# Attention projections with heads of 16: f32 matmuls exchanged for three products of rounded f32r pieces

### Which function is being tuned?

```python
x = x + _L0_attn_ref(_layernorm(x), Wq, Wk, Wv, Wo)                  # heads of 16, causal
x = x + _L0_xattn_ref(_layernorm(x), ctx_1024, ctx_1024, mask, ...)  # heads of 16, keys masked
x = x + _L0_ffn_ref(_layernorm(x), ...)                              # 64 experts
x = x + _L1_attn_ref(_layernorm(x), Wq, bq, ...)                     # heads of 16, causal, rotary
x = x + _L1_xattn_ref(_layernorm(x), fside, fside, ...)              # heads of 64
x = x + _L1_ffn_ref(_layernorm(x), ...)

# each attention, per sequence:
q, k, v = heads(z @ Wq.T + bq), heads(src @ Wk.T + bk), heads(src @ Wv.T + bv)
y = softmax(mask(q @ k.T / 4)) @ v
out = y @ Wo.T + bo
```

### What does the change do?

The projections Q1, K1, V1 and OUT are no longer four f32 matmuls of 128x256 into their bank but twelve f32r matmuls of the same shape: for each of the four, the left operand's rest by the rounded weight, the rounded left operand by the weight's rest, and rounded by rounded. For that, every operand is there twice, as rounded piece 0 and as rest, piece 1.

- `zT` and `yT`: ScalarE's copy out of the bank now rounds into piece 0 (`round_out`) and no longer frees the bank; VectorE then subtracts piece 0 from the bank into piece 1 (`take_rest`) and frees it. In VectorE's order the rest of Z stands between the values and the maxima of pair 3, that of YT between the maxima of pairs 5 and 6.
- the weights: at the phase start ScalarE rounds all four, and GpSimd subtracts (`split_weights`), after its clearing and ahead of its first step. The tensor engine waits for each at its first use.
- the context in the cross attention: first thing in a step, ScalarE rounds (`round_source`) and GpSimd subtracts (`split_source`), for the sequence whose keys are made in that step. K1 waits for this, and SyncE loads the next context into the buffer when it is done, where it waited for V1 before.

```diff
+        zT = [sb(f"zT{p}", [P, DC, S], F32R) for p in range(2)]
+        split = {key: [sb(f"{key}_{p}", [P, DC, D], F32R) for p in range(2)] for key in ("wq", "wk", "wv", "wo")}
...
-                            sp.wait_ge(a_ready[V1 % 2], made(pair * 2 + u - 1, V1))
+                            sp.wait_ge(src_split, pair * 2 + u + 1)
                             load_src(pair * 2 + u + 2, u)
...
+                def split_weights():
+                    for i, (key, w) in enumerate((("wq", wq), ("wk", wk), ("wv", wv), ("wo", wo))):
+                        pool.wait_ge(w_rounded, i + 1)
+                        pool.tensor_tensor(split[key][1][:, :, :], w[:, :, :], split[key][0][:, :, :].bitcast(F32), ALU.subtract).then_inc(w_split, 1)
+
+                def split_source(b, u):
+                    if exists(b):
+                        pool.wait_ge(src_rounded, b + 1)
+                        pool.tensor_tensor(src_of[u][1][:, :, :], srcT[u][:, :, :], src_of[u][0][:, :, :].bitcast(F32), ALU.subtract).then_inc(src_split, 1)
...
+                split_weights()
+
                 def step(b, u):
+                    if c.keymask:
+                        split_source(b + 2, u)
                     inverse_deviation(b + 3)
...
+                def take_rest(step, use, pieces, rounded):
+                    b = step + OF[use]
+                    if exists(b):
+                        dve.wait_ge(rounded, b + 1)
+                    rows = a_bank(step, use)
+                    if rows is not None:
+                        dve.tensor_tensor(pieces[1][:, :, :], rows[:, :].rearrange("p (g q) -> p g q", q=S), pieces[0][:, :, :].bitcast(F32), ALU.subtract).then_inc(a_free[use % 2], 1)
...
                     take_rows(b, V1, bv, v[1 - u])
+                    take_rest(b, Z, zT, z_rounded)
                     maxima(b + 1, 3)
...
                     maxima(b + 1, 5)
+                    take_rest(b, YT, yT, y_rounded)
                     maxima(b + 1, 6)
...
+                def round_out(step, use, pieces, rounded):
+                    if exists(step + OF[use]):
+                        act.wait_ge(a_ready[use % 2], made(step, use))
+                        act.activation(pieces[0][:, :, :], a_ps[use % 2][:, :].rearrange("p (g q) -> p g q", q=S), ACT.Copy).then_inc(rounded, 1)
+
+                def round_source(b, u):
+                    if exists(b):
+                        act.wait_ge(src_in[u], src_count(b, u))
+                        if not (isinstance(b, int) and b < 2):
+                            act.wait_ge(a_ready[V1 % 2], made(b - 3, V1))
+                        act.activation(src_of[u][0][:, :, :], srcT[u][:, :, :], ACT.Copy).then_inc(src_rounded, 1)
+
+                act.wait_ge(loaded, 16 * len(loads))
+                for key, w in (("wq", wq), ("wk", wk), ("wv", wv), ("wo", wo)):
+                    act.activation(split[key][0][:, :, :], w[:, :, :], ACT.Copy).then_inc(w_rounded, 1)
+
                 def step(b, u):
+                    if c.keymask:
+                        round_source(b + 2, u)
...
-                    copy_out(b, Z, zT[:, :, :])
+                    round_out(b, Z, zT, z_rounded)
...
-                    copy_out(b, YT, yT[:, :, :])
+                    round_out(b, YT, yT, y_rounded)
...
+                        if isinstance(b, int) and b == 0:
+                            pe.wait_ge(w_split, {Q1: 1, K1: 2, V1: 3}[use])
                         if c.keymask and use == K1:
-                            pe.wait_ge(src_in[u], src_count(b, u))
+                            pe.wait_ge(src_split, b + 1)
...
-                                e = pe.matmul(to[:, t * D:(t + 1) * D], xT[:, cc, t * P:(t + 1) * P], w[:, cc, :], start=cc == 0, stop=cc == DC - 1)
+                                for x_piece, w_piece in ((1, 0), (0, 1), (0, 0)):
+                                    e = pe.matmul(to[:, t * D:(t + 1) * D], xT[x_piece][:, cc, t * P:(t + 1) * P], w[w_piece][:, cc, :],
+                                                  start=cc == 0 and x_piece == 1, stop=cc == DC - 1 and x_piece + w_piece == 0, skip_group_check=True)
```

More of the change, by code:

```diff
@@ L660, in narrow_attention_phase @@
             srcT = [sb(f"srcT{i}", [P, DC, S]) for i in range(2)]
+            src_of = [[sb(f"srcT{i}_{p}", [P, DC, S], F32R) for p in range(2)] for i in range(2)]
             loads += [(mask_i, "mask")]
@@ L668, in narrow_attention_phase @@
         z = [sb(f"z{i}", [P, TT, D]) for i in range(2)]
-        zT = sb("zT", [P, DC, S])
+        zT = [sb(f"zT{p}", [P, DC, S], F32R) for p in range(2)]
+        split = {key: [sb(f"{key}_{p}", [P, DC, D], F32R) for p in range(2)] for key in ("wq", "wk", "wv", "wo")}
         if c.rope:
@@ L688, in narrow_attention_phase @@
         yn = sb("yn", [P, TT, D])
-        yT = sb("yT", [P, DC, S])
+        yT = [sb(f"yT{p}", [P, DC, S], F32R) for p in range(2)]
         loaded = sem("loaded")
@@ L704, in narrow_attention_phase @@
         tick = sem("tick")
+        w_rounded = sem("w_rounded")
+        w_split = sem("w_split")
+        z_rounded = sem("z_rounded")
+        y_rounded = sem("y_rounded")
+        src_rounded = sem("src_rounded")
+        src_split = sem("src_split")
         if c.rope:
@@ L745, in over_steps, with src_count @@
                 step(b, b % 2)
+        def src_count(b, u):
+            return (b // 2 + 1) * 16 if isinstance(b, int) else (b - u) * 8 + 16
         def t_heads(g):
@@ L996, in _ @@
             def _(act):
-                act.wait_ge(loaded, 16 * len(loads))
                 def exps(b, g):
@@ L1130, in use_bank @@
                     if use == OUT:
+                        if isinstance(b, int) and b == 0:
+                            pe.wait_ge(w_split, 4)
                         pe.wait_ge(a_free[YT % 2], emptied(step, YT))
@@ L1141, in use_bank @@
                     elif use in (Q1, K1, V1, OUT):
-                        w = {Q1: wq, K1: wk, V1: wv, OUT: wo}[use]
+                        w = split[{Q1: "wq", K1: "wk", V1: "wv", OUT: "wo"}[use]]
                         xT = yT if use == OUT else zT
                         if c.keymask and use in (K1, V1):
-                            xT = srcT[u if use == K1 else 1 - u]
+                            xT = src_of[u if use == K1 else 1 - u]
                         for t in range(TT):
                             for cc in range(DC):
-                                e = pe.matmul(to[:, t * D:(t + 1) * D], xT[:, cc, t * P:(t + 1) * P], w[:, cc, :], start=cc == 0, stop=cc == DC - 1)
+                                for x_piece, w_piece in ((1, 0), (0, 1), (0, 0)):
+                                    e = pe.matmul(to[:, t * D:(t + 1) * D], xT[x_piece][:, cc, t * P:(t + 1) * P], w[w_piece][:, cc, :],
+                                                  start=cc == 0 and x_piece == 1, stop=cc == DC - 1 and x_piece + w_piece == 0, skip_group_check=True)
                     elif use in (Q2A, Q2B, K2A, K2B):
@@ L1173, in use_bank @@
                     e.then_inc(a_ready[k], 1)
-                def src_count(b, u):
-                    return (b // 2 + 1) * 16 if isinstance(b, int) else (b - u) * 8 + 16
                 def step(b, u):
```

### What does the profiler show before the change?

How to read it: one execution, slowest core, us unless ns; L and a number is a source line. 1 busy time by engine, 2 the same in 40 slices (tenths; PEclk the granted TensorE clock), 3 DMA queues, 4 the chain that set the end, 5 groups by cost and what they waited for, 6 DMA issues and landing times. The chain is left out here.

```text
span 4677.9 us, 94332 instructions
## 1 busy us (share of the span) xinstructions
PE 4122.6 (88%) x32104; PEld 3174.0 (68%) x32104; DVE 2486.3 (53%) x5893; ACT 1834.3 (39%) x3775; POOL 2134.5 (46%) x2316
## 2 busy tenths in 40 slices
PE   6999799965699998599969997999999998499991
PEld 5787566643278887499957774666666665399991
DVE  4554366548945543355545553555555554855542
ACT  2444255534023332233324443555555553155550
POOL 1110122112066665476545443666666664256665
PEclk9999799977799999799979998999999998599995
DMA  1000000000079999798800003433333331165653
GB/s 51 0 0 1 24 12 9 7 20 22 14 237 299 298 297 242 208 302 296 283 27 1 0 1 109 105 93 80 104 103 87 86 103 33 73 221 216 224 184 112
DMA packets 290095, 536.30 MB, mean 115 GB/s; under 512 B 35824, under 2 KB 132080, under 8 KB 278896
## 3 DMA queue, kind: packets, MB, share of 16 engines
q1 hardware_dynamic: 149232, 336.43, 20.6%
q0 software_dynamic: 107264, 136.38, 13.1%
q10 hardware_dynamic: 33408, 60.83, 3.4%
HBM read 376.23 MB, written 140.51 MB: 110 GB/s over the span
## 5 line engine op out<-in xcount | busy, mean ns | idle before, releaser
L1699 POOL DMA_INDIRECT L_ffn_xin<-zs,L_ffn_listed x464 | 508.4, 1096 | 421.1 <-PE L_ffn_bank L1723 194.2
L398 POOL TENSOR_TENSOR L_xattn_p<-L_xattn_p,L_xattn_rsum 128x1024 f32<-128x1024 f32 x256 | 484.7, 1893 | 271.4 <-DVE L_xattn_rsum L466 269.0
L433 DVE TENSOR_REDUCE L_xattn_negmax<-L_xattn_scores 128x2 f32<-128x1024 f32 x256 | 313.0, 1223 | 380.7 <-PE L_xattn_scores L540 380.6
L1729 PE MATMUL L_ffn_bank<-L_ffn_xT,L_ffn_w 128*128 128x256 f32 x1536 | 375.7, 389 | 34.9 <-DMA L_ffn_w<-in_L_ffn_w 16.9
L2032 POOL DMA_INDIRECT L_ffn_back<-ys,L_ffn_slots x320 | 316.6, 989 | 173.6 <-issue 71.6
L1003 ACT ACTIVATE L_attn_pT<-L_attn_bank 128x384 f32<-128x384 f32 x512 | 223.3, 488 | 384.6 <-PE L_attn_bank L1092 384.6
L491 ACT ACTIVATE L_xattn_p<-L_xattn_scores,L_xattn_negmax 128x512 f32<-128x512 f32 x512 | 346.6, 687 | 16.8 <-DVE L_xattn_negmax L433 16.1
L1792 ACT ACTIVATE L_ffn_xT<-L_ffn_bank 128x512 f32<-128x512 f32 (+1 forms) x232 | 137.9, 594 | 540.8 <-DVE L_ffn_yo L1942 360.6
L1729 PEld LDWEIGHTS L_ffn_bank<-L_ffn_xT,L_ffn_w 128*128 128x128 f32 x1536 | 282.6, 194 | 73.3 <-issue 28.1
L537 PE MATMUL L_xattn_scores<-L_xattn_kT,L_xattn_qT 64*128 64x512 f32 x1024 | 290.5, 644 | 13.9 <-ACT L_xattn_p L491 12.0
L902 DVE TENSOR_REDUCE L_attn_negmax<-L_attn_bank 128x1 f32<-128x128 f32 x512 | 146.3, 286 | 269.2 <-PE L_attn_bank L1092 269.2
(11 more groups left out here) (331 smaller groups left out, 11022.2 us busy)
## 6 DMA issues: line engine op xcount, KB each, us to landing
L_ffn_w<-in_L_ffn_w SPq DMA_DIRECT2D x80, 1024.0 KB, 5.2
L_ffn_w<-in_L_ffn_w SPq DMA_DIRECT2D x192, 384.0 KB, 5.2
ys<-L_ffn_yo ACTq DMA_DIRECT2D x232, 256.0 KB, 4.9
kv<-kv_k_row SPq DMA_DIRECT2D x128, 256.0 KB, 3.8
kv<-kv_v_row SPq DMA_DIRECT2D x128, 256.0 KB, 3.8
L_xattn_mask<-in_L_xattn_mask POOLq DMA_DIRECT2D x256, 128.0 KB, 2.6
L_xattn_kT<-kv SPq DMA_DIRECT2D x16, 2048.0 KB, 10.0
L_xattn_v<-kv SPq DMA_DIRECT2D x16, 2048.0 KB, 15.2
```

The lines of the kernel that those rows point to most:

```text
L398: pool.tensor_tensor(p[:, s % 4, :, :], p[:, s % 4, :, :], rsum[:, s % 2, :, None].to_broadcast([P, 2, c.keys]), ALU.mult).then_inc(n_read ...
L433: dve.tensor_reduce(negmax[:, s % 2, :], s_ps[s % 2][:, :, :], AX.X, ALU.max, negate=True).then_inc(m_ready, 1)
L1699: pool.indirect_dma_start(xin[j % U][:, t, :], None, zs, bass.IndirectOffsetOnAxis(ap=listed[:, 2 * j + t:2 * j + t + 1], axis=0)).then_in ...
L1729: return pe.matmul(out, a[0], b[0], start=first, stop=last)
```

### How long did it take before?

| | |
|---|---|
| time, median of three runs | 4670.85 us (4669.63 to 4676.36) |
| profiled execution: its time, its span | 4679.62 us, 4677.9 us |
| busy: PE, PEld, DVE, ACT, POOL | 88, 68, 53, 39, 46% of the span |
| mean granted clock of the tensor engine | 0.925 of full speed |

### Did it help?

Faster: a run takes 0.73% less time than it did.

The changed kernel takes 4634.5 us (median of six runs, 4626.5 to 4643.0) beside 4669.2 us before (six runs): the ratio is 0.9927, with a 95% interval from 0.991 to 0.9943. That is 34.7 us less, where some 30 less was forecast. The profiled execution took 4626.5 us. It was the fastest of the six, and that of before, 4679.6, was above all six of before, so the 53 us between the two traces are more than the change gave. I therefore compare the traces by phase. The length of a phase is read from GpSimd's first clearing in it to VectorE's last addition to x.

What follows compares the result with a forecast made beforehand. TensorE was taken to bound the middle steps, engine chains the phase starts. Bank savings of 59.5 us, less waits 2.2, 4.2 and 1, K2A 9 and starts 13.3, gave 30 us off 4670.85: 4641 us, range 4618 to 4668.

Steps and rivals of the forecast that it cites:

- The saving of a bank: Each of 192 projection banks goes from 1.73 to 1.42 us, saving 0.31 us; 59.5 us in all.
- The pace: Each f32r product in a projection bank takes 0.118 us at full clock.
- rival 1: f32r products take 0.109 us, so a projection bank saves 0.42 us; 21 us more, 4620 us; chance 0.08.
- rival 3: Weight loads bound projection banks, twelve taking 2.24 us, 0.51 more than today; kernel slower, 4790 us; chance 0.06.
- The waits for the rest: TensorE waits 0.07 us before causal queries, 0.26 in cross attention, 0.04 at M0; costs 2.2, 4.2 and 1 us.
- Rival 2: VectorE's new chain is longer, costing TensorE 0.2 to 0.4 us at some 90 places; about 20 us, 4661 us; chance 0.16.
- K2A: Key transposes in the last narrow attention, set by GpSimd 12.12 us after the query bank; 9 us of saving lost.
- The starts: First query banks come 4.6, 6.6 and 4.6 us later in the three phases; 15.8 us together, 13.3 net.
- What came back: Net of all terms over the three phases: 59.5 - 2.2 - 4.2 - 1 - 9 - 13.3 = 30 us.
- The term for this in the prediction: At phase starts f32 banks take 3.57 us and save about twice as much; two a phase give 2.5 us back.
- The chances: Faster than 4661.5 us 0.75, within 0.2% of before 0.13, slower 0.12.

Runs made afterwards that it cites:

- the second trace of after: The changed kernel once more, with nothing edited: 4626.6 us (four runs), ratio 0.9914; its three phases together 1436.1 us.
- the two runs: Changed kernel with products of rounded rows ahead of those of their rest, alone and with the second sequence's deviation formed earlier: 4653.4 and 4655.3 us.

### Why was the prediction right, point by point?

It said 4641 us, 30 less than before, in a range from 4618 to 4668; measured are 4634.5, and 34.7 less. The phases that it spoke of gave 34.6 in the first pair of traces and 31.6 with the second trace of after.

- **The saving of a bank** was put at 0.31 us: 1.73 to 1.42. Without the rests the steps are 1.21 us shorter than before in the first self attention and 1.26 in the cross attention, 0.30 and 0.32 a bank: 59 us in all. But both sizes were too small, and their difference held: the four f32 banks of a step of the first self attention take 1.73, 1.82, 1.88 and 1.73, and the new ones 1.53, 1.53, 1.59 and 1.51. I had taken one bank between two like ones, and a row of products between like ones, where most banks have an edge of about 0.1 us. From start to start a bank saves only 0.25; part of the rest lies ahead of the banks, as the 2.01 to 1.93 from Z to the queries does.
- **The pace**: 0.12 us, neither 0.109 (rival 1) nor 0.135 and more (rival 3). The page "TensorE: Matmul & The Clock Gate" of the Trainium skill (What overlaps and what doesn't) says that a weight load overlaps running matmuls only where the row groups differ. Here the twelve loads of 0.19 us and their products, all over the same rows, take 1.53 us together, which disagrees with it. Rival 3 has a slip: twelve loads of 0.19 take 2.28 us and not 2.24.
- **The waits for the rest**: 0.1 for 0.07 expected in the causal phases, 0.19 for 0.26 in the cross attention, 0.07 for 0.04 at M0. Taking the rest away gave 0.1 and 0.24 there. The hand-over from ScalarE to VectorE was 0.03, near the 0.05 that I took, and that from VectorE to the tensor engine 0.05 where I took 0.10. Rival 2 did not come.
- **K2A**: 12.1 to 12.2 us behind the query bank, before and after. The middle step is 0.51 shorter, 0.55 expected; undoing two of the four banks did not move it.
- **The starts**: 5.4, 7.6 and 5.1 us later, where I had 4.6, 6.6 and 4.6. A subtraction took 1.25 to 1.40, not 1.16: a quarter of the row's time was too little for a quarter of its size.
- **What came back**: the sum by these sizes is 59 - 3.2 - 4.0 - 7.8 - 18.1 (32 x 0.1 in the causal phases, 16 x 0.25 in the cross attention, 13 steps x 0.60 at K2A, and the three starts), 26 us, and 32 to 35 were measured. The 6 to 9 us lie in the first steps and behind the last query bank of each phase. Behind it the three phases got 5.0, 3.9 and 5.4 us shorter, the last one only 1.1 in the second trace; between the second and third query banks the cross attention even got 2.4 us longer. Banks at half the pace save more (3.57 to 2.73 us at the start of the first phase), and the stretch at the lower clock falls on other work; how much each gives is not shown. The term for this in the prediction, 2.5 us, was too small by 3 to 6. It is the one part that I can't size: two traces of the same code differ by 4 us there.
- **The chances**: what is listed for faster adds up to 0.78 and not 0.75.

So the steps were right, in mechanism and in size. The starts cost 2.3 us more than said, and the ends of the phases gave back more than that. That 34.7 lies so near to 30 is in part luck, since single phases swing by 4 us.

### What carries over to other kernels?

Cost a saving on a bound engine by the step in which it stands, not by the instruction: here two of four shorter banks gave nothing in one phase, because a chain of another engine set the same point some 12.1 us behind a third. Work put at the start of a phase lies on a chain in which every engine waits, so put there only what the first use needs, in the order of use. And where a kernel gets longer in code that was not edited, look at the turns of its loops before you explain it by data or clock.

### What did the runs show of the hardware that I had not expected?

- The idle time at the turn of a long loop on the tensor engine hangs on where the loop lies in its instructions: 1.9 us and 5.3 us for a shift by six instructions, with 31 us in one phase of six turns. Only this one shift was tried. What the engine does in that time no profile here shows, and why six instructions decide it is open. The 7 to 9 us by which that attention was shorter in after than in before are not explained by it: its turns in before idle 2.1 us. They lie in code that was not edited, in a trace that was longer than all six timed runs of before, and I count them as no merit of the change.
- An addition of two SBUF tiles of 128x256 on VectorE took 0.42 us alone, and 1.49 when it started after an addition of GpSimd in SBUF, 0.29 past the end of that. So the engines meet not only at semaphores. The subtraction from a bank of PSUM took 0.68 to 0.69 beside GpSimd as well as alone.
- A start of accumulation on one half of a bank cuts off the sum in the other half, if that is not complete. The page "PSUM — Partial Sum Buffer" of the Trainium skill (The four PSUM rules) says that a first matmul clears the marks of its whole 2 KiB bank; the two runs agree, and one start for both halves mended it.
